# One decoder block on one core: the weight-preparation stage reordered

## The diff under test

SyncE issues the first rows of x ahead of all weights, and the six vectors that the first stage needs are issued by ScalarE; seven further small inputs follow in_w. VectorE takes the row statistics of the first tile ahead of every split; ScalarE normalises two blocks after the fc_w splits and two after the out_w splits, and the transposes are issued between the two halves of cproj_w and after them. The raw parts of conv_w and of in_w get other buffers, and the difference of the conv taps is made in two halves. The sums of fc_w with ln_b and of the scaled fc_w with ones are made with the weight blocks as the stationary operand and one moving column each, so that they come out as columns; the two transposes behind them are gone. Five small VectorE operations on mask and biases move from the first stage into the last tile. In the diff below, long runs of removed lines and some context are left out.

```diff
-        fc_rows = pb("fc_rows", [P, MID])
+        ones16 = pb("ones16", [P, 1], F16)
         raw_conv_d = xn[:, :, :].rearrange("p s d -> p (s d)")
         cb16 = pb("cb16", [P, 2, KI], F16)
-        vec = pb("vec", [P, 4 * KI + 3 * KD])
+        vec = pb("vec", [P, 4 * KI])
         g256 = pb("g256", [P, KI])
-        tri_f = xn[:, 2, 0:P]
+        tri_f = pb("tri_f", [P, P])
         conv_bv, ln_gv, ln_bv, cproj_bv = [vec[:, n * KI:(n + 1) * KI] for n in range(4)]
-        bqv, bkv, bvv = [vec[:, 4 * KI + n * KD:4 * KI + (n + 1) * KD] for n in range(3)]
-        raw_in = [stage[:, k, :] for k in range(KD - 1)] + [raw2]
-        raw_conv = in_w[:, 1, :, :].rearrange("p k n -> p (k n)").bitcast(F32)
+        raw_in = [stage[:, 0, :], stage[:, 1, :]] + [raw1[:, KI * D + h * KD * D:KI * D + (h + 1) * KD * D] for h in range(2)]
+        raw_conv = [stage[:, 2, :], xs[:, 1, :, :].rearrange("p s d -> p (s d)")]
...
@@ -269,8 +268,7 @@
         bd_zero = sem("bd_zero")
-        FC_B_JOB, FC_B_COL_JOB, FC_G_JOB, OUT_B_JOB, FC_G_COL_JOB = range(5)
-        W2_JOB = FC_G_COL_JOB + 1
+        FC_B_JOB, FC_G_JOB, OUT_B_JOB, W2_JOB = range(4)
         JOBS = W2_JOB + KD
...
@@ -318,41 +315,43 @@
         def prep_sp(sp):
             kn = "(k p) n -> p k n"
-            for n, v in enumerate([conv_b, ln_g, ln_b, cproj_b]):
...
-            sp.dma_start(bo_row[:, :], bo.partition_broadcast(P)).then_inc(landed["small"], 16)
+            half = [slice(h * KI // 2, (h + 1) * KI // 2) for h in range(2)]
+            fc_raw, out_raw, cproj_raw = [w.rearrange(kn, p=P) for w in (fc_wT, out_wT, cproj_w)]
+            conv_raw = conv_wT.rearrange("p (q n) -> p q n", q=CONV_N)
+            sp.dma_start(xs[:, 0, :, :], x_v[0, 0]).then_inc(x_landed[0], 16)
             for h in range(2):
-                q = slice(h * KI // 2, (h + 1) * KI // 2)
...
-
+                sp.dma_start(raw_fc_half[h], fc_raw[:, half[h], :]).then_inc(landed[f"fc{h}"], 16)
+            for h in range(2):
+                sp.dma_start(raw_out[:, half[h], :], out_raw[:, half[h], :]).then_inc(landed[f"out{h}"], 16)
+            for h in range(2):
+                sp.dma_start(raw_cproj[:, half[h], :], cproj_raw[:, half[h], :]).then_inc(landed[f"cproj{h}"], 16)
+                for s in (2 * h, 2 * h + 1):
+                    transpose_x(sp, 0, s)
+            for q in range(CONV_N):
+                sp.dma_start(raw_conv[q], conv_raw[:, q, :]).then_inc(landed[f"conv{q}"], 16)
             sp.wait_ge(p_whi, FC_N)
             sp.wait_ge(p_wlo, FC_N)
             sp.wait_ge(p_job, FC_B_JOB + 1)
-            for k in range(KD):
...
-                transpose_x(sp, 0, s)
+            for k in range(2):
+                sp.dma_start(raw_in[k], in_wT[k * P:(k + 1) * P, :]).then_inc(landed[f"in{k}"], 16)
+            sp.wait_ge(p_whi, CONV_PIECE)
+            sp.wait_ge(p_wlo, CONV_PIECE)
+            for k in range(2, KD):
+                sp.dma_start(raw_in[k], in_wT[k * P:(k + 1) * P, :]).then_inc(landed[f"in{k}"], 16)
+            sp.dma_start(bq_raw[:, :], bq).then_inc(landed["late"], 16)
+            for n, v in enumerate([bk, bv]):
+                sp.dma_start(bkv16[:, n, :], v).then_inc(landed["late"], 16)
+            sp.dma_start(tri_f[:, :], tri_in).then_inc(landed["late"], 16)
+            sp.dma_start(prio[:, :], prio_in).then_inc(landed["late"], 16)
+            sp.dma_start(masku[:, :, :], mask).then_inc(landed["late"], 16)
+            sp.dma_start(bo_row[:, :], bo.partition_broadcast(P)).then_inc(landed["late"], 16)
+
+            sp.wait_ge(p_whi, IN_PIECE)
+            sp.wait_ge(p_wlo, IN_PIECE)
+            sp.dma_start(xs[:, 1, :, :], x_v[0, 1]).then_inc(x_landed[1], 16)
             sp.wait_ge(p_whi, PIECES)
             sp.wait_ge(p_wlo, PIECES)
-            sp.dma_start(xs[:, 1, :, :], x_v[0, 1]).then_inc(x_landed[1], 16)
-
             sp.dma_start(ctx_raw, ctxT.rearrange(kn, p=P)).then_inc(landed["ctx"], 16)
             sp.dma_start(wk_raw, Wk.rearrange(kn, p=P)).then_inc(landed["wk"], 16)
             sp.dma_start(wv_raw, Wv.rearrange(kn, p=P)).then_inc(landed["wv"], 16)
@@ -361,16 +360,19 @@
             pool.memset(mhalf[:, :], -0.5).then_inc(p_const, 1)
             pool.memset(ones16[:, :], 1.0).then_inc(p_const, 1)
-            pool.wait_ge(landed["conv"], 16)
...
-                               ALU.subtract).then_inc(p_dif, 1)
             pool.wait_ge(p_const, 2)
             ln_factors(pool, 0)
             for s in range(SUBS):
                 xt_lo_part(pool, 0, s)
+            xt_all(pool, 0)
+            for q in range(CONV_N):
+                pool.wait_ge(landed[f"conv{q}"], 16)
+                taps = raw_conv[q].rearrange("p (g q o) -> p g q o", q=2, o=P)
+                r = slice(q * KD * P * 2, (q + 1) * KD * P * 2)
+                pool.tensor_tensor(raw_conv_d[:, r].rearrange("p (g o) -> p g o", o=P), taps[:, :, 0, :],
+                                   taps[:, :, 1, :], ALU.subtract).then_inc(p_dif, 1)
+
         def prep_pe(pe):
             def slot(n):
                 at_least(pe, p_evac, n - 7)
@@ -378,38 +380,30 @@
             pe.wait_ge(landed["small"], 16 * SMALL)
-            pe.wait_ge(landed["fc"], 32)
+            for h in range(2):
+                pe.wait_ge(landed[f"fc{h}"], 16)
             o = slot(FC_B_JOB)
-            for k in range(KI):
-                mm = pe.matmul(o[:, :], ln_bv[:, k:k + 1].to_broadcast([P, P]), raw_fc[k],
-                               start=(k == 0), stop=(k == KI - 1))
+            for c in range(KD):
+                for k in range(KI):
+                    mm = pe.matmul(o[:, c:c + 1], raw_fc[k][:, c * P:(c + 1) * P], ln_bv[:, k:k + 1],
+                                   start=(k == 0), stop=(k == KI - 1))
             mm.then_inc(p_job, 1)
-
...
-            to_columns(FC_B_COL_JOB, FC_B_JOB)
             pe.wait_ge(p_const, 2)
             pe.wait_ge(p_wlo, FC_PIECE + FC_N)
             o = slot(FC_G_JOB)
-            for k in range(KI):
-                for q in range(2):
-                    mm = pe.matmul(o[:, :], ones16[:, :], fc_w[:, q, k, :], start=(k + q == 0),
-                                   stop=(k == KI - 1 and q == 1))
+            for c in range(KD):
+                for k in range(KI):
+                    for q in range(2):
+                        mm = pe.matmul(o[:, c:c + 1], fc_w[:, q, k, c * P:(c + 1) * P], ones16[:, :],
+                                       start=(k + q == 0), stop=(k == KI - 1 and q == 1))
             mm.then_inc(p_job, 1)
-            pe.wait_ge(p_vec, 8)
+            pe.wait_ge(p_vec, 4)
             pe.wait_ge(p_wlo, OUT_PIECE + OUT_N)
             product3(pe, slot(OUT_B_JOB)[:, :],
                      [(cb16[:, 0, k:k + 1].to_broadcast([P, P]), cb16[:, 1, k:k + 1].to_broadcast([P, P]),
                        out_w[:, 0, k, :], out_w[:, 1, k, :]) for k in range(KI)]).then_inc(p_job, 1)
-            to_columns(FC_G_COL_JOB, FC_G_JOB)
             for m in range(KD):
                 o = slot(W2_JOB + m)
@@ -424,44 +418,48 @@
             pe.wait_ge(p_wlo, PIECES)
         def prep_act(act):
+            for n, v in enumerate([conv_b, ln_g, ln_b, cproj_b]):
+                act.dma_start(vec[:, n * KI:(n + 1) * KI], v).then_inc(landed["small"], 16)
+            act.dma_start(ident[:, :], ident_in).then_inc(landed["small"], 16)
+            act.dma_start(fc_bs[:, :], fc_b).then_inc(landed["small"], 16)
+
             def split(n):
                 hi, lo, raw, scale = piece(n)
-                if n in (IN_PIECE, IN_PIECE + 2):
-                    act.wait_ge(landed[f"in{(n - IN_PIECE) // 2}"], 32)
                 act.activation(hi, raw, ACT.Copy, scale=scale).then_inc(p_whi, 1)
-            act.wait_ge(landed["fc"], 32)
...
-            split(CONV_D_PIECE)
             def w2_hi(m):
                 act.wait_ge(p_job, W2_JOB + m + 1)
                 act.activation(w2[:, 0, m, :], job_bank(W2_JOB + m)[:, :], ACT.Copy,
                                scale=W2_SCALE / W_SCALE ** 2).then_inc(p_hi, 1)
-            w2_hi(0)
...
-            split(IN_PIECE + 2)
+            act.wait_ge(p_vec, 2)
+            for k in range(FC_N):
+                if k % (KI // 2) == 0:
+                    act.wait_ge(landed[f"fc{k // (KI // 2)}"], 16)
+                split(FC_PIECE + k)
+            normalise_x(act, 0, 0, 0)
+            normalise_x(act, 0, 0, 1)
+            act.activation(cb16[:, 0, :], cproj_bv, ACT.Copy, scale=W_SCALE).then_inc(p_cb, 1)
+            for h in range(OUT_N):
+                act.wait_ge(landed[f"out{h}"], 16)
+                split(OUT_PIECE + h)
+            normalise_x(act, 0, 0, 2)
+            normalise_x(act, 0, 0, 3)
+            act.wait_ge(p_wlo, CPROJ_PIECE)
+            for n in range(CPROJ_N):
+                act.wait_ge(landed[f"cproj{n // 2}"], 16)
+                split(CPROJ_PIECE + n)
+            for q in range(CONV_N):
+                act.wait_ge(landed[f"conv{q}"], 16)
```

(128 more changed lines are left out.)

## What the kernel has to compute

```
x = x + gated_conv_mlp(layernorm(x))          # B = 4, S = 1024, D = 512
    p = h @ in_proj_w.T                       # 512 -> 2 x 1024, halves h and gate
    h = (causal grouped conv of 4 taps, 8 groups, of h + conv_b) * silu(gate)
    m = silu(layernorm(h, ln_g, ln_b) @ fc_w.T + fc_b) @ cproj_w + cproj_b
    y = (m + h) @ out_w.T
x = x + cross_attention(layernorm(x), ctx)    # 64 keys, 8 heads, Wq, Wk, Wv, Wo and biases
x = x + router_ffn(layernorm(x), Wg, We, be)  # 8 experts with a capacity, shared We
```

## The kernel as it stood

| | |
|---|---|
| median of 3 runs | 1339.84 us (1339.42 to 1340.47) |
| the profiled execution | 1342.69 us, its span 1340.8 us |
| TensorE busy in the span | 1283.5 us (96%) |
| VectorE, ScalarE, GpSimd busy | 811.0, 571.0, 518.8 us |
| granted TensorE clock at 50:60, 60:70, 70:80, 80:90 us | 1.00, 0.73, 0.50, 0.92 |
| TensorE busy at 50:60, 60:70, 70:80, 80:90 us | 9.93, 0.00, 3.78, 10.00 us |

### Its profile

How to read it: one execution, slowest core, us unless ns; L and a number is a source line. 1 busy time by engine, 2 the same in 40 slices (tenths; PEclk the granted TensorE clock), 3 DMA queues, 4 the chain that set the end, 5 groups by cost and what they waited for, 6 DMA issues and landing times. The chain is left out here.

```text
span 1340.8 us, 20333 instructions
## 1 busy us (share of the span) xinstructions
PE 1283.5 (96%) x7036; PEld 667.1 (50%) x7036; DVE 811.0 (60%) x1981; ACT 571.0 (43%) x1408; POOL 518.8 (39%) x528
## 2 busy tenths in 40 slices
PE   4779999999999999999999999999997999999997
PEld 1335445545545544554554555455453555555553
DVE  4657437635643842653584374376575888888875
ACT  3544314323432431432343243144385666666652
POOL 0314402421430441242143044124305777777764
PEclk9979999999999999999999999999998999999999
DMA  8430110021011011001101101101210121211111
GB/s 293 154 122 1 30 65 1 1 32 64 1 32 63 1 28 59 11 1 32 64 1 32 64 1 25 68 4 63 63 64 9 33 64 49 63 50 61 52 41 40
DMA packets 62584, 63.65 MB, mean 47 GB/s; under 512 B 42513, under 2 KB 43281, under 8 KB 60561
## 3 DMA queue, kind: packets, MB, share of 16 engines
q1 hardware_dynamic: 62480, 62.32, 15.0%
HBM read 36.09 MB, written 16.78 MB: 39 GB/s over the span
## 5 line engine op out<-in xcount | busy, mean ns | idle before, releaser
L70 PE MATMUL bank<-xT,in_w 128*128 128x512 f16 x512 | 195.1, 381 | 16.3 <-DVE in_w L471 16.3
L72 PE MATMUL bank<-xT,in_w 128*128 128x512 f16 x512 | 195.0, 381 | 0.0
L71 PE MATMUL bank<-xT,in_w 128*128 128x512 f16 x512 | 195.0, 381 | 0.0
L1071 POOL TENSOR_TENSOR hsum<-hh 128x512 f32<-128x512 f32 x8 | 10.2, 1271 | 320.6 <-DVE hh L949 320.6
L1071 POOL TENSOR_TENSOR hsum<-hsum,hh 128x512 f32<-128x512 f32 x48 | 61.1, 1272 | 174.4 <-DVE hh L949 174.4
L821 ACT ACTIVATE work<-bank 128x512 f16<-128x512 f32 x64 | 37.3, 582 | 174.9 <-PE bank L72 174.9
L953 DVE SCALAR_TENSOR_TENSOR hT<-hh,hT 128x512 f16<-128x512 f32 x64 | 74.2, 1160 | 44.6 <-ACT hT L843 44.6
L843 ACT ACTIVATE hT<-hh 128x512 f16<-128x512 f32 x64 | 40.3, 630 | 139.4 <-DVE hh L949 139.4
L70 PE MATMUL bank<-hT,conv_fc_w 128*128 128x512 f16 x256 | 97.0, 379 | 0.0
L71 PE MATMUL bank<-hT,conv_fc_w 128*128 128x512 f16 x256 | 97.0, 379 | 0.0
L72 PE MATMUL bank<-hT,conv_fc_w 128*128 128x512 f16 x256 | 97.0, 379 | 0.0
(11 more groups left out here) (253 smaller groups left out, 3264.1 us busy)
## 6 DMA issues: line engine op xcount, KB each, us to landing
xs<-in_x_dram SPq DMA_DIRECT2D x8, 1024.0 KB, 5.1
x_scratch<-xs SPq DMA_DIRECT2D x8, 1024.0 KB, 3.9
out_dram<-xs SPq DMA_DIRECT2D x32, 256.0 KB, 2.0
xs<-x_scratch SPq DMA_DIRECT2D x24, 256.0 KB, 3.1
stage<-in_in_wT_dram SPq DMA_DIRECT2D x3, 1024.0 KB, 12.8
stage<-in_fc_wT_dram SPq DMA_DIRECT2D x2, 1024.0 KB, 9.1
raw<-in_out_wT_dram SPq DMA_DIRECT2D x2, 1024.0 KB, 13.5
raw<-in_cproj_w_dram SPq DMA_DIRECT2D x1, 2048.0 KB, 18.5
```

Of the source, the lines that this page charges most:

```text
L70: pe.matmul(out, l_hi, r_hi, start=start and n == 0, stop=False)
L71: pe.matmul(out, l_hi, r_lo, start=False, stop=False)
L72: mm = pe.matmul(out, l_lo, r_hi, start=False, stop=stop and n == last)
L1071: pool.tensor_tensor(hsum[:, :], first_h, hh[:, g % 2, :], ALU.add)\
```

## Timing with the edit

New time over old: 0.9864, so faster.

The changed kernel takes 1322.2 us (median of 4 runs, 1322.12 to 1322.27), the kernel before 1340.15 us (1339.42 to 1341.81): a ratio of 0.9864, 95% interval 0.9847 to 0.9881, so 18 us faster. The forecast was 1322.

What follows compares the result with a forecast made beforehand. It took TensorE's own jobs to bound the first stage: 11 + 14 + 7 + 5 + 21 = 58 us, in-projection at 60 instead of 76.2, gaining 16 us plus about 2 from the clock: 1322 us, range 1315 to 1335.

Steps and rivals of the forecast that it cites:

- The main cause: First stage: TensorE's 16.29 us wait before in-projection leaves the path; start at 60 instead of 76.2, gaining 16 us.
- The step that names the bound: First stage: with the wait off the path, TensorE's own jobs bound it, w2 ending at 58 us.
- The sum's terms: TensorE's jobs up to the end of w2 in the first stage: 11 + 14 + 7 + 5 + 21 = 58 us.
- the fc_g term: First stage, fc_g sum in column form: 64 f16 loads at 0.098 us or somewhat more, 7 us.
- The fc_b term: First stage, fc_b sum in column form: 64 fp32 weight loads for 16, 14 us at full clock.
- The clock: At the start of in-projection: about 2 us more gained because TensorE's clock does not fall.
- the counter-argument: First stage: one-column matmuls may leave the clock low, products start slow, w2 ends at 76; slower by over 0.2%: 0.04.
- The work moved into the last tile: Last tile: about 3 us of added VectorE work should lie under TensorE's output products.
- The side that lost: Low clock in column jobs (24 and 13 us), w2 ending at 76, last tile's work showing: 1343 us; chance 0.04.

## Review

### Why the prediction was right, and where a term of it was off

**The main cause.** Before, TensorE ended the w2 products at 59.9 us and waited 16.29 us for the last split of in_w, because the row statistics, the normalisation and the transposes of the first tile stood between the splits. With them moved under the early loads, the in-projection starts at 60.32 us instead of 76.22, and at a granted clock of 1.00 instead of 0.50. With only these parts put back at their late place in the changed kernel, TensorE waited 13.20 us again, started at 76.03, and the kernel took 1341.4 us against 1340.5 before: the whole gain went.

**How the 18 us divide.** The parts don't add up by themselves. The early normalisation alone, made on the kernel before, gave 7.8 us (1332.7 us): its rows stood ahead of fc_w behind thirteen small transfers, so TensorE's first job, which waits for fc_w, started at 20.9 us, and its transposes stood behind all loads. In the changed kernel that job starts at 12.6, and with the small inputs back on SyncE ahead of all loads it started at 20.1 and the kernel took 1330.9 us, 8.7 more than the changed one; the in-projection there started 7.5 us later. So of the 10.5 us between the early normalisation alone and the whole change, 8.7 belong to the head start of the weights, and the order of the transposes, the column form and the new buffers have some 2 left between them. The head start counts only once the normalisation is off the path: with the normalisation late, a first job 5 us earlier than before gave nothing (1341.4).

**The step that names the bound.** I said that the 16 us wait leaves and that TensorE's own jobs then bound the stage up to about 58 us. The end is right, the bound only half: VectorE's last split ends at 60.05 us, as late as TensorE's products. With the two sums in row form the products ended 5 us earlier, and the kernel took 1322.9 us, no less than with the column form, as TensorE then waited 3.40 us for VectorE and its granted clock fell to 0.50.

**The sum's terms.** In order, forecast and measured: start of the first job 11 and 12.6 us; fc_b in column form 14 and 13.8; fc_g 7 and 1.8; a wait for the out_w splits, which I had left out, 0 and 4.3; the output bias 5.2 and 7.2; w2 20.9 and 20.7. The sum is 58 against 60.4. So the fc_g term was mis-sized by 5.2 us, and the missing wait (4.3), a slow start of the output bias (2.0) and the later first job (1.6) took its place: the errors cancel to 2.4 us. The missing wait comes for the most part from the column form: VectorE must take the fc_b sum before it splits out_w, and waited 7.36 us for it; with the row form put back it waited 1.11, and TensorE 1.42 for the split.

**The fc_b term was met by luck.** I put it at 14 us at full clock beside a mean load of 0.26 us; 64 of those are 16.6 us, and I gave no working for 14. The 0.26 was itself a mean of two paces: in the kernel before, a load of this job took 0.34 us up to 23 us and 0.19 from there on.

```profile
22.95 0.34 PEld L384 LDWEIGHTS bank<-stage,vec 128*128 128x128 f32 x1 [0.52 <-issue]
23.69 0.19 PEld L384 LDWEIGHTS bank<-stage,vec 128*128 128x128 f32 x1 [0.40 <-issue]
```

In the column form the median load took 0.333 us and the shortest 0.285, so the job ran at the slower pace all through, not at the faster one that I had assumed. The profile's clock row reads 1.00 in both kernels there, through the change of pace as well, so that this pace is the clock is not shown.

**The clock.** I gave it about 2 us, and it returned 2.5 at the first in-projection. But the output bias, behind the column jobs and a 4.29 us wait, ran its first nine matmuls at 0.59 to 0.63 us, the pace that the first in-projection before had at a granted clock of 0.50. So a part of the loss seems to have moved there, as the counter-argument had it for the products. The profile's clock row reads 1.00 at that place, so this rests on the durations alone; and whether the column jobs or the wait brought it about was not tested apart. With the two sums in row form and a wait of 1.42 us the same matmuls took 0.38 us. The slow pace did not reach w2, whose matmuls took 0.38 us throughout.

**The work moved into the last tile.** I said that it would lie under TensorE's products. From the first in-projection to the making of the mask behind the last tile it is 933.8 us before (76.22 to 1010.01) and 931.2 after (60.32 to 991.54):

```profile
1010.01 1.22 DVE L1395 TENSOR_SCALAR maskb<-masku 128x2048 f32<-128x2048 uint8 x1
991.54 1.22 DVE L1382 TENSOR_SCALAR maskb<-masku 128x2048 f32<-128x2048 uint8 x1
```

The first line is from the kernel before. The difference of 2.6 us is that of the clock at the start (2.5), so the moved work, 2.7 us on VectorE at 934 us, adds nothing that these traces show.

**The side that lost.** The slower outcome (w2 ending at 76 us, because the clock stays low through the column jobs) needed 24 us for the fc_b job and 13 for fc_g. They took 13.8 and 1.8, so even at the slower pace, at which the fc_b job did run, the prices were too high.

### What to carry to other kernels

When an engine idles at the end of a setup stage, follow the wait back to the first instruction of the late chain that could have run earlier, and ask what it really needs: the statistics here needed only 1 MB of rows and stood behind all splits. A head start of the loads is worth its microseconds only once nothing later waits for another chain, so undo parts one at a time in both directions; here a first job 5 us earlier gave nothing with the normalisation late, and one 7.4 us earlier gave 8.7 us with it early. And put the transfers that wait for compute ahead of those loads that nobody needs yet, where they share a queue: ScalarE's longest wait for a transpose was 1.45 us with conv_w and half of cproj_w behind the first transposes, and 5.52 us with all loads up to conv_w ahead of them.

### What the runs showed that I had not expected

64 f16 matmuls of one column with 64 weight loads take 1.84 us, 29 ns for each pair, though a single load is shown with 107 ns; they overlap. The fp32 pairs take 215 ns each (13.78 us for 64), over seven times as long. The Trainium skill, "TensorE: Matmul & The Clock Gate", section "Weight-path perf modes — Fast Weight Load (FWL) and DoubleRow", says that the fast weight load is on for 128 weights of a type other than fp32; by that rule the f16 job is the quick one, and the trace agrees in the direction. The Trainium skill's section "Wait — 56ns, not 53.3ns?" on the same page puts a floor of about 25 ns between matmuls however small they are; the 29 ns lie just above it. How much of the factor of seven is due to the type is open: the fp32 loads took 333 ns here, and down to 190 ns in the row form.

GpSimd and VectorE slow each other. The second conv split took 4.43 us beside GpSimd's difference of the taps (4.31 us), where the same form took 2.28 alone. The timeline of GpSimd after:

```profile
38.98 2.36 POOL L373 TENSOR_TENSOR xn<-stage 128x1024 f32<-128x1024 f32 x1 [8.87 <-DMA stage<-in_conv_wT_dram]
41.38 4.31 POOL L373 TENSOR_TENSOR xn<-xs 128x1024 f32<-128x1024 f32 x1
```

The first half, which VectorE's split overlaps for the last 0.55 us only, took 2.36 us. The Trainium skill, "SBUF — State Buffer", section "Who interferes with whom", says that a VectorE instruction with two SBUF inputs contends with a GpSimd instruction that reads SBUF; the splits have two such inputs, and the trace agrees: the 4.43 us stand against 2.28. In the kernel before, GpSimd's difference lay beside the four splits of cproj_w instead: they took 8.29 us there and 4.63 in the changed kernel.
